# First FFN on three bf16 parts, earlier operand loads, and the cross attention's context projections made during the output's quantisation

## The diff under test

The diff does three things. In the first FFN the inputs and the hidden values are each split into three bf16 parts (high, middle and low: a ScalarE copy to bf16, a VectorE subtraction, a second copy and a second subtraction), the integer weights are held in bf16, and each product is three bf16 matmuls where it was one in fp32; the rounds are written out, with the next round's transposes and the last round's down products placed between the gate and up pairs, and the conversion of the weights is put ahead of the cross attention's queries. The operand loads of the first heads are issued as their parts become ready: the keys of two heads after the key copies, the queries after all copies, both ahead of the wait for the pads; the same for the second attention. The context projections (keys, and ten of the value items) are placed behind the first attention and ahead of the output's transposes, the other four behind the output's projection; ScalarE copies the values out and GpSimd adds their bias row. The new semaphores and the `turned` semaphore, which tells when the attention's last output has been turned, go with it.

```diff
--- before.py
+++ after.py
@@ -81,10 +81,11 @@
 A0 = attention_plan(True, S)
 A1 = attention_plan(False, C)
 
-ACT_ITEMS = [("xiT", 4), ("z", T), ("qk0", 16), ("o0", H), ("yiT", 4), ("xT0", 8), ("kT", 8), ("pT", 4 * T),
+ACT_ITEMS = [("xiT", 4), ("z", T), ("qk0", 16), ("o0", H), ("kT", 8), ("vxa", 10), ("yiT", 4), ("vxb", 4),
+             ("xT0", 8), ("pT", 4 * T),
              ("xT1", 8), ("wk", 4), ("xT2", 8), ("wq", 4), ("xT3", 8), ("o1", H),
              ("xqT", 4), ("gam", 4), ("hT", T)]
-DVE_ITEMS = [("attn0", A0["items"]), ("yo", T), ("vx", CT + 1), ("qx", 2 * T), ("down", T),
+DVE_ITEMS = [("attn0", A0["items"]), ("yo", T), ("qx", 2 * T), ("down", T),
              ("k1", 8), ("q1", 8), ("v1", CT + 1), ("attn1", A1["items"]), ("ff1", T)]
 
 
@@ -219,12 +220,21 @@
         qt0 = [at(21632 + i * 256, 256).rearrange("p (k q) -> p k q", k=KD) for i in range(2)]
         smx = at(22144, 16)
 
-        wg = at(23000, KD * F0).rearrange("p (k n) -> p k n", k=KD)
-        wu = at(24536, KD * F0).rearrange("p (k n) -> p k n", k=KD)
-        wd = at(26072, M0 * D).rearrange("p (m n) -> p m n", m=M0)
         w_ff0 = at(23000, 4608)
-        hT0 = at(0, M0 * 512).rearrange("p (m s) -> p m s", m=M0)
-        sg = [at(3072 + i * 512, 512) for i in range(2)]
+        wb = at(27608, 2304).bitcast(BF16)
+        wg = wb[:, 0:KD * F0].rearrange("p (k n) -> p k n", k=KD)
+        wu = wb[:, KD * F0:2 * KD * F0].rearrange("p (k n) -> p k n", k=KD)
+        wd = wb[:, 2 * KD * F0:].rearrange("p (m n) -> p m n", m=M0)
+        x_half = XT[:, :, :].rearrange("p k s -> p (k s)")
+        x3 = [x_half[:, 0:S].bitcast(BF16).rearrange("p (k s) -> p k s", k=KD),
+              x_half[:, S:2 * S].bitcast(BF16).rearrange("p (k s) -> p k s", k=KD),
+              at(19720, S).bitcast(BF16).rearrange("p (k s) -> p k s", k=KD)]
+        h3 = [[at(off + 1536 * p_, 1536).bitcast(BF16).rearrange("p (m s) -> p m s", m=M0) for p_ in range(3)]
+              for off in (0, 29912)]
+        hval = [at(13192 + i * 512, 512) for i in range(2)]
+        hrest = [at(14216 + i * 512, 512) for i in range(2)]
+        xrest = [at(15240 + i * 512, 512) for i in range(2)]
+        sg = [at(16264 + i * 512, 512) for i in range(2)]
 
         wqT = at(5000, HP * D).rearrange("p (h n) -> p h n", h=HP)
         wkT = at(7048, HP * D).rearrange("p (h n) -> p h n", h=HP)
...
@@ -350,9 +360,6 @@
                     sp_.dma_start(y, x).then_inc(A["ld_nm"][h % NB], 16)
 
             def operands(A, keys_of):
-                for h in range(NB):
-                    load_queries(A, h)
-                    keys_of(h)
                 load_maxima(A, 0)
                 for h in range(H):
                     if h + 1 < H:
@@ -371,8 +378,15 @@
                 g = DH * (h % 8)
                 load_keys(S1, h, [FK[n][g:g + DH, h // 8, :] for n in range(3)], CP)
 
+            RA.emptied(sp_, "qk0", 3)
+            keys0(0)
+            keys0(1)
+            RA.all_emptied(sp_, "qk0")
+            load_queries(S0, 0)
+            load_queries(S0, 1)
+            load_queries(S0, 2)
+            keys0(2)
             sp_.wait_ge(s["pads"], 13)
-            RA.all_emptied(sp_, "qk0")
             operands(S0, keys0)
 
             sp_.wait_ge(s["yi_ready"], 1)
@@ -404,9 +418,12 @@
                     x = kmt[32 * b:32 * b + CT, :]
                     y = bass.AP(tensor=row.tensor, offset=row.offset + 32 * b, ap=[[pitch, 1], [128, CT], [1, 32]])
                     sp_.dma_start(y, x).then_inc(s["km_loaded"], 16)
-            sp_.wait_ge(s["km_loaded"], 16 * 4 * NB)
-
-            sp_.wait_ge(s["low_done"], 5 + 16)
+            sp_.wait_ge(s["low_done"], 5 + 8)
+            for h in range(NB):
+                keys1(h)
+            sp_.wait_ge(s["low_done"], 5 + 12)
+            for h in range(NB):
+                load_queries(S1, h)
             operands(S1, keys1)
 
             RD.all_emptied(sp_, "v1")
@@ -554,6 +571,26 @@
             attention(S0, "attn0", "o0")
 
 
+            def cross_inputs(name, first, last_):
+                for n, (j, x0, x1) in enumerate(VX[first:last_]):
+                    b = RA.to_fill(pe, name, n)
+                    for k in range(KD):
+                        last = pe.matmul(b[:, x0:x1], ctxT[:, k, P * j:P * j + P], wx0[:, 2, k, x0:x1],
+                                         start=k == 0, stop=k == KD - 1)
+                    last.then_inc(RA.full, 1)
+
+            pe.wait_ge(s["ld_wx"], 144)
+            pe.wait_ge(s["ld_ctx"], 16)
+            for o in range(KD):
+                for c in range(4):
+                    w = min(512, CP - 512 * c)
+                    b = RA.to_fill(pe, "kT", 4 * o + c)
+                    for k in range(KD):
+                        last = pe.matmul(b[:, 0:w], wx0[:, 1, k, P * o:P * o + P], ctxT[:, k, 512 * c:512 * c + w],
+                                         start=k == 0, stop=k == KD - 1)
+                    last.then_inc(RA.full, 1)
+            cross_inputs("vxa", 0, 10)
+
             pe.wait_ge(s["yi_ready"], 1)
             transpose_tiles("yiT", xi, bf=True)
             RA.all_emptied(pe, "yiT")
@@ -566,26 +603,10 @@
                     last.then_inc(RD.full, 1)
 
 
-            pe.wait_ge(s["ld_wx"], 144)
-            pe.wait_ge(s["ld_ctx"], 16)
-
+            cross_inputs("vxb", 10, CT + 1)
             transpose_tiles("xT0", X, normed=0)
-            for o in range(KD):
-                for c in range(4):
-                    w = min(512, CP - 512 * c)
-                    b = RA.to_fill(pe, "kT", 4 * o + c)
-                    for k in range(KD):
-                        last = pe.matmul(b[:, 0:w], wx0[:, 1, k, P * o:P * o + P], ctxT[:, k, 512 * c:512 * c + w],
-                                         start=k == 0, stop=k == KD - 1)
-                    last.then_inc(RA.full, 1)
-            for n, (j, x0, x1) in enumerate(VX):
-                b = RD.to_fill(pe, "vx", n)
-                for k in range(KD):
-                    last = pe.matmul(b[:, x0:x1], ctxT[:, k, P * j:P * j + P], wx0[:, 2, k, x0:x1],
-                                     start=k == 0, stop=k == KD - 1)
-                last.then_inc(RD.full, 1)
-            RA.all_emptied(pe, "kT")
-            RD.all_emptied(pe, "vx")
+            RA.all_emptied(pe, "xT0")
+            pe.wait_ge(s["v0_ready"], 2)
 
             def cross_queries(t, n):
 
@@ -651,26 +672,55 @@
 
 
 
-            pe.wait_ge(s["gu_ready"], 1)
-            transpose_tiles("xT1", X, normed=T)
+            def ff0_transposes(i):
+                for k in range(KD):
+                    o = RA.to_fill(pe, "xT1", 2 * i + k)
+                    if i:
+                        pe.wait_ge(s["xr_done"], 2 * i + k - 1)
+                    for q in range(4):
+                        if k == 0:
+                            pe.wait_ge(s["normed"], T + 4 * i + q + 1)
+                        last = pe.transpose(o[:, P * q:P * q + P], X[:, 4 * i + q, P * k:P * k + P], identf[:, :])
+                    last.then_inc(RA.full, 1)
+
+            def gate_up(i, m):
+
+                e = M0 * i + m
+                if e >= 2:
+                    pe.wait_ge(s["gu_ready"], e - 1)
+                for w, o in ((wg, bank[4 + 2 * (m % 2)]), (wu, bank[5 + 2 * (m % 2)])):
+                    for k in range(KD):
+                        for n in range(3):
+                            last = pe.matmul(o, w[:, k, P * m:P * m + P], x3[n][:, k, 512 * i:512 * i + 512],
+                                             start=k == 0 and n == 0, stop=k == KD - 1 and n == 2)
+                last.then_inc(s["h_ready"], 1)
+
+            def ff0_down(i, half):
+
+                pe.wait_ge(s["hl_done"], M0 * i + M0)
+                for q in (2 * half, 2 * half + 1):
+                    o = RD.to_fill(pe, "down", 4 * i + q)
+                    for m in range(M0):
+                        for n in range(3):
+                            last = pe.matmul(o[:, 0:D], h3[i % 2][n][:, m, P * q:P * q + P], wd[:, m, :],
+                                             start=m == 0 and n == 0, stop=m == M0 - 1 and n == 2)
+                    last.then_inc(RD.full, 1)
+
+            pe.wait_ge(s["w_conv"], 1)
+            ff0_transposes(0)
+            for i in range(4):
+
+                pe.wait_ge(s["xl_done"], 2 * i + 2)
+                for m in range(M0):
+                    gate_up(i, m)
+                    if m == 0 and i < 3:
+                        ff0_transposes(i + 1)
+                    if m in (2, 3) and i:
+                        ff0_down(i - 1, m - 2)
             RA.all_emptied(pe, "xT1")
-            with pe.Fori(0, 4) as i:
-                for m in range(M0):
-
-                    pe.wait_ge(s["gu_ready"], i * M0 + max(m, 1))
-                    for w, o in ((wg, bank[4 + 2 * (m % 2)]), (wu, bank[5 + 2 * (m % 2)])):
-                        for k in range(KD):
```

(185 more changed lines are left out.)

## What the kernel has to compute

```python
def _L0_xattn_ref(query, keys, Wq, bq, Wk, bk, Wv, bv, mask):
    q = query @ Wq + bq
    k = keys @ Wk + bk
    v = keys @ Wv + bv
    scores = jnp.einsum('bqd,bkd->bqk', q, k) * scale
    scores = jnp.where(mask == 0, jnp.asarray(-1000000000.0, scores.dtype), scores)
    alphas = jax.nn.softmax(scores, axis=-1)
    context = jnp.einsum('bqk,bkd->bqd', alphas, v)
    return context
...
def _L0_ffn_ref(x, w_gate, w_up, w_down):        # w_*: integers -127..127, hidden size 768
    wg = _dequant(w_gate, x.dtype)                # w * 1/127
    wu = _dequant(w_up, x.dtype)
    wd = _dequant(w_down, x.dtype)
    gate = jnp.einsum('bsd,hd->bsh', x, wg)
    up = jnp.einsum('bsd,hd->bsh', x, wu)
    h = jax.nn.silu(gate) * up
    return jnp.einsum('bsh,dh->bsd', h, wd)
...
x = _layernorm(x + _L0_attn_ref(x, ...))          # the output y is quantised (bitlinear) before Wp
x = _layernorm(x + _L0_xattn_ref(x, ctx_1024, ...))
x = _layernorm(x + _L0_ffn_ref(x, ...))
x = _layernorm(x + _L1_attn_ref(x, ...))
x = _layernorm(x + _L1_xattn_ref(x, ctx_1024, ...))
x = _layernorm(x + _L1_ffn_ref(x, ...))
```

## The kernel as it stood

| | before |
|---|---|
| time, median of 3 (lowest, highest) | 2214.18 us (2213.60, 2220.83) |
| profiled execution: its time, its span | 2217.61 us, 2215.8 us |
| PE busy | 1883.7 us, 85% of the span |
| DVE (VectorE) busy | 1466.9 us, 66% |
| ACT (ScalarE) busy | 1042.7 us, 47% |
| chain that ended last | PE 74%, DVE 16%, ACT 5%, issue 4% |
| FFN gate and up matmuls, L663 (192 records, two to a matmul) | 83.2 us busy |
| FFN down matmuls, L671 (192 records) | 42.5 us busy |
| FFN product on DVE, 128x512 (L1509), one | 692 ns |
| FFN Silu on ACT, 128x512 (L1082), one | 597 ns |
| quantisation of the output, from its first reduction to the output's transposes | 602.49 to 618.9 us |
| last scores' values on PE before it | end at 600.9 us |

### Its profile

How to read it: one execution, slowest core, us unless ns; L and a number is a source line. 1 busy time by engine, 2 the same in 40 slices (tenths; PEclk the granted TensorE clock), 3 DMA queues, 4 the chain that set the end, 5 groups by cost and what they waited for, 6 DMA issues and landing times.

```text
span 2215.8 us, 67209 instructions
## 1 busy us (share of the span) xinstructions
PE 1883.7 (85%) x30476; PEld 1198.7 (54%) x30476; DVE 1466.9 (66%) x2013; ACT 1042.7 (47%) x1856; POOL 66.1 (3%) x43
## 2 busy tenths in 40 slices
PE   2269999999859999799999996799999999992796
PEld 1226666666436666555545443356666666651696
DVE  4758888888455555422312436789999999957797
ACT  3417777777722322311100003168888888892332
POOL 1000000000000000000131002000000000000000
PEclk8559999999969999899999998789999999996898
DMA  3021111111011111200000000200101111010000
GB/s 129 0 44 24 31 31 31 32 31 32 3 72 45 59 44 59 86 0 0 0 0 0 1 0 1 40 16 16 30 16 30 25 21 29 17 51 1 1 0 39
DMA packets 24042, 60.33 MB, mean 27 GB/s; under 512 B 13416, under 2 KB 13928, under 8 KB 22888
## 3 DMA queue, kind: packets, MB, share of 16 engines
q1 hardware_dynamic: 23784, 56.38, 10.6%
HBM read 29.99 MB, written 2.10 MB: 14 GB/s over the span
## 4 chain that ended last, share of the span: by engine, by line
PE 74%; DVE 16%; ACT 5%; issue 4%; DVEq 1%; DMA 1%; POOL 0%; SPq 0%; ACTq 0%
PE ps L472 13%; PE ps L493 11%; PE ps L509 11%; DVE mxp L1377 5%; PE ps L608 4%; PE ps L630 4%; PE ps L926 4%; PE ps L663 4%; ACT arena L1005 3%; PE ps L802 3%; PE ps L739 3%; PE ps L704 2%; PE ps L713 2%; PE ps L671 2%; PE ps L437 1%
## 5 line engine op out<-in xcount | busy, mean ns | idle before, releaser
L1005 ACT ACTIVATE arena<-ps 128x512 f32<-128x512 f32 x1472 | 780.2, 568 | 300.3 <-PE ps L493 197.9
L1377 DVE TENSOR_REDUCE mxp<-ps 128x1 f32<-128x1024 f32 (+4 forms) x896 | 824.4, 953 | 146.4 <-PE ps L478 65.3
L493 PE MATMUL ps<-arena 99*32 99x512 bf16 (+3 forms) x5888 | 560.0, 369 | 10.9 <-ACT arena L1005 9.5
L509 PE MATMUL ps<-arena 128*32 128x128 f32 (+3 forms) x11776 | 560.1, 265 | 0.1
L472 PE MATMUL ps<-arena 97*32 97x512 bf16 (+4 forms) x6656 | 470.6, 356 | 70.5 <-DVE mxp L1377 55.6
L509 PEld LDWEIGHTS ps<-arena 128*32 128x32 f32 x11776 | 318.8, 110 | 164.8 <-issue 2.0
L472 PEld LDWEIGHTS ps<-arena 97*32 97x32 bf16 x6656 | 162.7, 98 | 204.0 <-DVE mxp L1377 120.5
L493 PEld LDWEIGHTS ps<-arena 99*32 99x32 bf16 x5888 | 156.9, 94 | 63.7 <-ACT arena L1005 34.0
L608 PE MATMUL ps<-arena 128*128 128x512 f32 (+1 forms) x256 | 93.8, 520 | 7.8 <-DVE X L1478 5.8
L630 PE MATMUL ps<-arena 128*128 128x256 f32 (+1 forms) x416 | 92.7, 380 | 1.6 <-ACT arena L1074 1.6
L926 PE MATMUL ps<-arena 128*128 128x128 f32 x768 | 91.9, 277 | 0.1
(11 more groups left out here) (209 smaller groups left out, 1894.7 us busy)
## 6 DMA issues: line engine op xcount, KB each, us to landing
arena<-arena SPq DMA_DIRECT2D x288, 64.0 KB, 2.5
arena<-in_mask SPq DMA_DIRECT2D x16, 800.5 KB, 4.4
arena<-arena SPq DMA_DIRECT2D x96, 52.0 KB, 2.2
arena<-in_w_lin SPq DMA_DIRECT2D x1, 4096.0 KB, 12.3
arena<-in_w_ff SPq DMA_DIRECT2D x1, 2304.0 KB, 8.7
X<-in_x SPq DMA_DIRECT2D x1, 2048.0 KB, 7.8
arena<-arena SPq DMA_DIRECT2D x128, 2.0 KB
out_x<-X SPq DMA_DIRECT2D x1, 2048.0 KB, 6.3
```

Source lines behind the costliest of these rows:

```text
L493: last = pe.matmul(o[G * g:G * g + G, lo:QC], KT[h % NB][0:KROWS, P * j + G * g:P * j + G * g + G], QT[h % NB][0:KROWS, c * QC + lo:c * QC ...
L509: last = pe.matmul(o[G * g:G * g + G, P * c + G * b0:P * c + P], V[h % 2][:, j, :], Pr[u % 4].rearrange("p (b g i) -> p b g i", b=4, g=4)[ ...
L1005: act.activation(Pr[u % 4][:, lo:QC], SU[u % 2][:, lo:QC], ACT.Exp, scale=A["scale"]).then_inc(A["pr"], 1)
L1377: dve.tensor_reduce(mxp[:, t, a0 // 1024:a0 // 1024 + 1], o[:, 0:w], AX.X, ALU.max).then_inc(RW.free, 1)
```

## Timing with the edit

Faster: a run takes 2.6% less time than it did.

| | before | after |
|---|---|---|
| time, median (lowest, highest), four runs each, side by side | 2214.62 us (2213.60, 2220.83) | 2159.51 us (2157.18, 2159.84) |
| ratio after / before | | 0.9743, 95% interval 0.9724 to 0.9762: faster |
| profiled execution: time, span | 2217.61, 2215.8 us | 2159.84, 2158.1 us |
| PE, DVE, ACT busy | 1883.7, 1466.9, 1042.7 us | 1859.1, 1498.8, 1073.2 us |
| granted clock, mean | 0.927 | 0.929 |

The chain that ended last is cut here into stretches by its own pieces. Attention 0 is the first attention; the rest is everything from the first projection behind the FFN on.

The account below looks back on a forecast made before the run. The kernel was taken as bound by what stands on its one chain, with PE the limit in the first FFN. Savings of 9 + 20 + 32 = 61 us gave 2153 us, range 2138 to 2174.

Parts of the forecast that it names:

- the FFN's term: First FFN: three bf16 matmuls for each fp32 one, and a first block starting 7 us earlier, save about 32 us.
- the two others: Start of attention 0, about 9 us saved, and context projections moved into PE's idle time, about 20 us saved.
- 105 us on the rounds: First FFN's four rounds: matmuls 93, transposes 5, last split 5, split waits some 2; 131 us before.
- pairs and down products at the full clock: First FFN: gate and up blocks take 15.5 us and down blocks 7.8, 93 us in the four rounds.
- the last split before the last down block: End of the first FFN's rounds: this split costs 5 us.
- split waits of 2 us inside the rounds: First FFN's rounds: waits for splits cost some 2 us.
- The first pair, forecast 7 us earlier: First FFN: the first block starts 7 us earlier, as weight conversion and three quarters of the transposes no longer precede it.
- The start of the first attention: Attention 0: first-head loads no longer wait for the last pad, so about 9 us are gone.
- that step: Attention 0: with keys and queries on their way before the last pad ends, PE starts at once.
- The context projections: Cross attention: 23.9 us of PE work moves to idle time during quantisation; about 20 us gone after delays.
- The step that was mis-sized: Cross attention: the square root behind four more value copies and the wait for the last transposed copy cost 2 us.

Follow-up runs that it names:

- run 19: Not a run: the words come from "had run 19 us ahead of the root before", said of the square root's table load in the kernel before.

## Review

### Why the prediction was right: the FFN's term held, the two others were 2 to 3 us too large

The prediction was 2153 us (2138 to 2174), as the sum of three savings: 9 us at the start of the first attention, 20 in the cross attention's preparation and 32 in the first FFN. Measured were 2159.51 us against 2214.62, and 57.7 us less span. The last term was not quite its own sum: 26 us in the rounds and 7 at the entry make 33.

**The main cause: the first FFN, 32.4 us of the 57.7.** From the end of the cross attention to the first projection behind the FFN the chain took 150.2 us before and 117.8 after. PE set the pace in both, and three bf16 matmuls with an exact bf16 weight cost it less than one in fp32: 15.54 us instead of 20.88 for six gate and up pairs, 8.03 instead of 10.62 for the four down products of a round (a down block). With fp32 put back and the new order kept, the stretch took 138.2 us: 20.4 us are the precision's, 12.0 the order's. The order's share lies at the entry, where the conversion of the weights and most of the transposes no longer stand ahead of PE's first pair (6.9 us from the cross attention to it instead of 19.1); the rounds took 131.3 us in the new order and 131.1 in the old. Precision took 24.8 us from the rounds and cost 4.4 at the entry, for the split of the first inputs. bf16 in the old order was not run. VectorE and ScalarE got 35 and 25 us more work in that stretch and stayed below PE: between 929.4 and 988.0 us PE was busy for 58.55 of 58.60 us. The Trainium skill states in "FP8 and Floating Point Precision", section "TensorE Precision Notes", that true fp32 takes four passes through the array. The traces agree: 0.87 us for a matmul of 512 columns in fp32 against 0.216 in bf16, a factor of 4.0.

**The FFN's term was right as a sum, and some of its parts cancelled.** The prediction put 105 us on the rounds, from the first pair to the first projection behind the FFN; they took 106.5. By the chain that is 94.3 of pairs and down products at the full clock (4 × 15.54 + 4 × 8.03; the forecast had 93), 2.6 of transposes (three times 0.87, where 5 was forecast: each takes 0.109 us and the forecast used 0.21), 5.0 for the last split before the last down block (993.3 to 998.25; forecast 5), and 4.5 of lower clock that it did not have: the first pair took 5.20 us instead of 2.59, at a granted 0.52, behind 11.3 us in which PE was busy for 2.2, and the last down block 9.95 instead of 8.03, at 0.80, behind those 5 us of idle time. Of the split waits of 2 us inside the rounds there were none. The first pair, forecast 7 us earlier behind the cross attention, came 7.8 earlier (11.3 instead of 19.1). That the parts missed by +1, −2, −2 and +4.5 us and still gave the forecast within 1.5 is luck; that PE set the pace and three bf16 matmuls cost three quarters of one in fp32 is not.

**The start of the first attention: 9 us forecast, 6.1 measured.** The forecast had keys and queries on their way before the last pad ends, and PE starting at once behind it; that step failed. The last pad ended at 116.1 us before and at 116.9 after, but the last operand copy ends at 113.75 after, and only then can the first head's six query loads be issued: five issues in 3.1 us and 2.5 us from the start of the sixth to its landing, at 119.4. The pad was no longer the last to end; the queries were. With the old order of loads alone put back, the first attention started 6.4 us later and ended 6.0 later; the second attention's loads were off the path in both kernels. That kernel's span was 8.4 us longer, since one block of the cross attention also ran at a lower clock, as told below.

**The context projections: 20 us forecast, 18.1 measured** with them put back alone (313.7 us from the end of the first attention to the end of the cross attention, against 295.6). The projections had held PE for 23.9 us on the chain. Keys and ten value tiles filled PE's idle time as foreseen, for 21.2 us. That made the transposes of the attention's output 3.3 us late where 2 had been forecast; 0.9 came back, as the transposes and their copies took 4.6 us at a granted 0.93 instead of 5.5 at 0.66, so the output's projection was 2.4 late. The step that was mis-sized is what the four last value items cost: 2 us had been put on them and on the wait for the last transposed copy together, but the square root of the layer norm came 5.9 us later behind the attention than before, 3.5 on top of the projection's 2.4. ScalarE took it in program order, behind copies that waited for PE, and its table load of 1.28 us, which had run 19 us ahead of the root before (at 624.09), now stood on the chain between the last copy and the root, whose input had been ready for 3.3 us. From the root to the queries both kernels took 10.3 us. So 23.9 less 5.9 gives the 18.1 measured. Part of the lateness can be undone: with the root ahead of those copies the root came 3.5 us earlier and the queries 1.8. The other half was lost on VectorE, where one piece of the normalisation took 1.91 us instead of 0.40 while GpSimd added a bias row. The Trainium skill puts in "ScalarE: Activation LUTs", section "What ACT_TABLE_LOAD costs", 1283 ns on the load and 1380 ns more on a drain. The load's 1.28 us agree; of the drain this chain shows nothing, as the last copy ends at 641.45 us, the load runs from 641.47 to 642.75 and the root starts at 642.76. For this kernel the measurement decides: the switch cost 1.3 us.

**The cross attention itself: none forecast, 1.7 us measured.** Its second score block took 7.51 us before and 5.81 after. The instructions are the same; PE's granted clock in the block was 0.77 before and 1.00 after. The kernel with only the loads put back had 7.51 at 0.77 again, and the three others that were tried, all with the new loads, 5.81 at 1.00. Whether the loads decide it, through the moment at which the block is reached, or chance does, stays open with one trace of each.

Together: 3 us fewer from the loads, 2 from the projections, 0.4 more from the FFN, 1.7 more from the clock in the cross attention, 0.7 lost behind the FFN; that is 57.7 where 61 had been forecast. The medians differ by 55.1, 2.6 less than the two profiled executions, which lies within the spread of the kernel before (2213.60 to 2220.83).

### What to carry to other kernels

Where PE sets the pace in fp32 and one operand is exact in bf16, three bf16 parts of the other cut PE's time by a quarter, provided the engines that split have room: compare their work per round with PE's new time, and charge the split's latency where nothing overlaps it, at the first inputs (4.4 us here) and at the end (5.0). When a wait is taken away, look up what ends second and price the rest of its path (here a copy, six issues and a landing). Work that is moved into idle time can sit in front of something small in an in-order queue; a square root that others wait for goes ahead of copies that nobody needs yet, which was worth 1.8 us here.

### What the runs showed of the hardware

- PE's granted clock differs between kernels in stages with the same instructions, and it moves terms of 1 to 2 us: the FFN's first pair took 4.09 us at 0.67 in one kernel and 5.20 at 0.52 in another, the cross attention's second scores 5.81 at 1.00 or 7.51 at 0.77, behind the same 1.9 us of idle time. Of a difference of 8.4 us in span, 6.0 lay in the stage that the loads start and 2 in a block at a lower clock. Single effects of a few microseconds are better read in their stretch of the chain than from the time.
- An idle time of PE can cost more than itself: behind the 5.0 us wait of the last split the down block took 9.95 us instead of 8.03, at a granted 0.80.
- A transpose of 128 columns in fp32 took PE 0.109 us in the rounds (8 in 0.87 us), and 0.215 in the kernel before ahead of its FFN, in a stretch with a granted clock of 0.64 (6.87 us busy for 32). The price of the same instruction read from a neighbouring stretch can be twice what it costs in a dense one.
- A VectorE instruction can be held up beside one of GpSimd: with the root ahead of the last value copies, one piece of the normalisation took 1.9 us while GpSimd's addition of 1.82 us ran, and the other 15 took 0.40 us. This was seen once, and no run took the addition away.
